# Causal mask of an attention block: from a mask product on TensorE to a multiply of the exponentials on VectorE

### What is the reference?

```python
q, k = _rope(q), _rope(k)                      # x: (8, 2048, 1024) f32, 8 heads of 128
s = jnp.einsum('bihd,bjhd->bhij', q, k) / D_HEAD
mask = (i < j)
s = s - 1e30 * mask
p = jax.nn.softmax(s, axis=-1)
o = jnp.einsum('bhij,bjhd->bihd', p, v)
r = jnp.einsum('bihd,hdm->bim', o, w_ao)
...
x = x + attn(layernorm(x))
x = x + ffn(layernorm(x))   # silu(x w1) * (x w3) @ w2, shared expert + top 2 of 8
```

### Which lines change?

In a diagonal step the masked triangle of 128 by 128 was put into the scores by a second product (identity times a triangle of -1e30) on top of the score product. That product goes. The triangle now holds ones and zeros, and VectorE multiplies the first 128 columns of the step's exponentials by it, in place; the product with V of the step waits for this. VectorE's multiply is the first thing that it does for a step, ahead of the division at a chunk's end and of the rotary products.

```diff
-    tri = np.where(r[:, None] > r[None, :], NEG, 0.0)
+    tri = np.where(r[:, None] > r[None, :], 0.0, 1.0)
...
     def pe_score(e, h, s, qc, kt):
...
-        diag = kt >= 4 * qc
-        sbk = ps[4 + k % 2]
-        mm = e.matmul(sbk[:, c0:512], qk_s(h, 1)[:, kt * 128:(kt + 1) * 128],
-                      qk_s(h, 0)[:, qc * 512 + c0:(qc + 1) * 512], start=True, stop=True)
-        if diag:
-            mm = e.matmul(sbk[:, c0:c0 + 128], identb, trimask, start=False, stop=True, skip_group_check=True)
-        mm.then_inc(sc_pe, 1)
+        e.matmul(ps[4 + k % 2][:, c0:512], qk_s(h, 1)[:, kt * 128:(kt + 1) * 128],
+                 qk_s(h, 0)[:, qc * 512 + c0:(qc + 1) * 512], start=True, stop=True).then_inc(sc_pe, 1)
     def pe_pv(e, h, s, qc, kt):
...
         e.wait_ge(ex_act, k + 1)
+        if kt >= 4 * qc:
+            e.wait_ge(tri_dve, 16 * h + 4 * qc + kt - 4 * qc + 1)
...
+    def dve_tri(e, h, s, qc, kt):
+        k = 40 * h + s
+        c0 = 128 * (kt - 4 * qc)
+        e.wait_ge(ex_act, k + 1)
+        d = pt[k % 4][:, c0:c0 + 128]
+        e.tensor_mul(d, d, trimask).then_inc(tri_dve, 1)
...
             for s, qc, kt in steps(h):
+                if kt >= 4 * qc:
+                    dve_tri(e, h, s, qc, kt)
                 if kt == 4 * qc + 3:
                     dve_oev(e, 4 * h + qc)
```

More of the change, by code:

```diff
@@ L232, in build_nc @@
     ex_act = sem("ex_act")
+    tri_dve = sem("tri_dve")
     pv_pe = sem("pv_pe")
```

### What does the profiler show before the change?

How to read it: one execution, slowest core, us unless ns; L and a number is a source line. 1 busy time by engine, 2 the same in 40 slices (tenths; PEclk the granted TensorE clock), 3 DMA queues, 4 the chain that set the end, 5 groups by cost and what they waited for, 6 DMA issues and landing times.

```text
span 1971.6 us, 30247 instructions; the slowest of 8 cores (1918.2 to 1971.6 us)
## 1 busy us (share of the span) xinstructions
PE 1705.4 (87%) x9704; PEld 826.4 (42%) x9704; DVE 497.3 (25%) x1012; ACT 507.5 (26%) x784; POOL 766.5 (39%) x827
## 2 busy tenths in 40 slices
PE   4878888886589999887799899898989899898996
PEld 2434444443234444433344444344444444343443
DVE  3334343332123332311112112121212112121111
ACT  3536666664112221100111111111111111111110
POOL 2255554441001110232145455354545455454553
PEclk9989999998789999998899999899999999999998
DMA  9999999999999999997662945748284854848112
GB/s 201 182 132 123 112 111 111 112 112 148 196 165 159 162 186 124 117 76 58 190 130 33 246 76 139 171 123 198 46 237 84 230 89 118 190 106 215 34 33 33
DMA packets 105954, 261.47 MB, mean 133 GB/s; under 512 B 55904, under 2 KB 56032, under 8 KB 103728
## 3 DMA queue, kind: packets, MB, share of 16 engines
q0 software_dynamic: 90912, 229.10, 70.0%
q1 hardware_dynamic: 14896, 30.45, 5.5%
HBM read 860.68 MB, written 109.39 MB: 492 GB/s over the span
## 4 chain that ended last, share of the span: by engine, by line
PE 54%; DMA 23%; issue 7%; another core or an unknown queue 6%; DVE 3%; ACT 3%; POOL 3%; DVEq 0%; POOLq 0%; SPq 0%; ACTq 0%
PE ps L590 13%; PE ps L589 12%; PE ps L617 12%; DMA w2v<-w,wvo 8%; DMA out<-xr 7%; DMA w13s<-w13b,wvo 5%; PE ps L485 4%; PE ps L528 3%; ACT al L1058 2%; PE ps L513 2%; PE ps L600 2%; DMA ot<-x 2%; PE ps L659 1%; POOL w2v L367 1%
## 5 line engine op out<-in xcount | busy, mean ns | idle before, releaser
L589 PE MATMUL ps<-w13s,xr 128*128 128x512 bf16 x1248 | 475.8, 381 | 24.2 <-DMA w13s<-w13b,wvo 17.9
L590 PE MATMUL ps<-w13s,xr 128*128 128x512 bf16 x1248 | 474.6, 380 | 1.2 <-issue 1.2
L617 PE MATMUL ps<-w2v,al 128*128 128x512 bf16 x1760 | 407.7, 389 | 78.0 <-DMA w2v<-w,wvo 48.7
L367 POOL DMA_INDIRECT w2v<-w,wvo x312 | 311.5, 998 | 184.2 <-issue 68.1
L812 DVE TENSOR_TENSOR al<-ps,al 128x512 bf16<-128x512 f32 x220 | 152.1, 691 | 684.5 <-ACT al L1066 586.1
L1066 ACT ACTIVATE al<-ps 128x512 bf16<-128x512 f32 x220 | 131.3, 597 | 748.7 <-PE ps L590 572.2
L617 PEld LDWEIGHTS ps<-w2v,al 128*128 128x128 bf16 x1760 | 170.5, 99 | 304.0 <-issue 117.3
L589 PE MATMUL ps<-w13s,al 128*128 128x512 bf16 x512 | 201.4, 393 | 23.4 <-DMA w13s<-w 23.4
L1058 ACT ACTIVATE al<-ps,negm 128x512 bf16<-128x512 f32 (+1 forms) x320 | 188.5, 622 | 71.6 <-PE ps L513 29.5
L590 PE MATMUL ps<-w13s,al 128*128 128x512 bf16 x512 | 200.8, 392 | 0.0
L589 PEld LDWEIGHTS ps<-w13s,xr 128*128 128x128 bf16 x1248 | 122.8, 98 | 155.2 <-issue 28.4
(11 more groups left out here) (122 smaller groups left out, 1396.0 us busy)
## 6 DMA issues: line engine op xcount, KB each, us to landing
w13b<-w POOLq DMA_DIRECT2D x32, 2048.0 KB
ot<-x SPq DMA_DIRECT2D x16, 512.0 KB, 30.9
xr<-x SPq DMA_DIRECT2D x16, 512.0 KB, 14.3
w13s<-w POOLq DMA_DIRECT2D x4, 2048.0 KB, 72.9
out<-xr SPq DMA_DIRECT2D x16, 512.0 KB, 15.5
out<-al POOLq DMA_DIRECT2D x16, 512.0 KB
w2v<-w,wvo POOLq DMA_INDIRECT x312
w2v<-w POOLq DMA_DIRECT2D x8, 512.0 KB, 79.3
```

Source lines behind the costliest of these rows:

```text
L367: e.indirect_dma_start(out=w2_s[:, j * 2048:(j + 1) * 2048], out_offset=None, in_=w2_d[0:NE * 1024, :], in_offset=bass.IndirectOffsetOnAxi ...
L589: e.matmul(ps[cc % 2], xs[:, kc * 128:(kc + 1) * 128], w13[:, w:w + 512], start=kc == 0, stop=kc == KC - 1)
L590: mm = e.matmul(ps[4 + cc % 2], xs[:, kc * 128:(kc + 1) * 128], w13[:, w + 512:w + 1024], start=kc == 0, stop=kc == KC - 1)
L617: mm = e.matmul(ps[6 + hf], eoT[n % 2][:, hc * 128:(hc + 1) * 128], w2_s[:, w:w + 512], start=hc == 0, stop=hc == 15)
```

### What were the times without the change?

| | |
|---|---|
| median of 3 runs | 1952.97 us |
| the profiled execution, its time | 1973.16 us |
| its span on the slowest core (core 5) | 1971.6 us |
| spans of the 8 cores | 1918.2 to 1971.6 us |
| busy: TensorE, VectorE, ScalarE, GpSimd | 87%, 25%, 26%, 39% |

### What was expected?

TensorE and ScalarE were taken to bound attention, DMA what follows; attention's slip of about 5 us would be absorbed by the wait for weights, summing to about zero: 1953.5 us, range 1949.5 to 1959.

### Did it help?

Change in run time: +1.3%.

The changed kernel takes 1985.3 us against 1954.7 us before (medians of four runs each); the ratio is 1.013, with a 95% interval of 1.008 to 1.019.

What follows compares the result with a forecast made beforehand.

Steps and rivals of the forecast that it cites:

- What limits the stage behind attention: After attention: the shared expert's first weights, landing 48 to 98 us after issue, set the pace; TensorE stands 23.4 us.
- What the mask products cost TensorE: In attention: 128 pipelined products of 222 ns hold TensorE for only 6 to 7 us, not 28.
- The size of attention's slip: At attention's end: 0 to 12 us later, about 5 expected.
- The hand-off: In 44 steps without projection work: 0.15 us of new wait each, about 7 us, with 2 us saved.
- the wait in VectorE's queue: In 84 steps with projection work: multiplies mostly hidden, some 4 us saved, some 5 us lost behind rotary products.
- That the slip would be given back whole: After attention: later loads land at the same time, the 23.4 us wait shrinks by attention's slip; sum about zero.
- The backlog at 432 us: In the DMA queue: about 30 us (47.5 less 17) ahead of the first shared load.
- The counter-case: In attention: multiplies held up 0.3 us in all 128 steps and more, about 1965 us; chance 0.18 slower by over 0.2%.

Runs made afterwards that it cites:

- early feed: Two weight conversions issued earlier, the last two of the rotary stage dropped: ratio to before 0.9984 on the changed kernel, 1.0000 on the kernel before.

### Why was the prediction wrong?

Forecast were 1953.5 us and no change worth measuring; measured were 1985.3 us against 1954.7, a ratio of 1.013 (1.008 to 1.019). The main cause: TensorE's product with V had to wait for a multiply at the back of VectorE's queue, which lengthened attention by 35 us (338.0 to 373.4 us); attention also paces the weight conversions that GpSimd sends to DMA, so DMA stood idle for about 32 us of it (core 5), and the stages behind, which are bound by DMA (its share is 1.00 to 1.01 between 466 and 830 us on core 5 in both kernels), came later. The numbers that show it: with 128 multiplies that TensorE does not wait for, attention is 339.5 us and the ratio 1.000; with the same long attention as the change and two of the conversions issued earlier the ratio is 0.998 (0.993 to 1.004); that early issue alone, on the kernel before, gives 1.000 (0.996 to 1.004).

**What limits the stage behind attention: right.** The prediction read that the shared expert's first weights, not the end of attention, set when it gets going. The 23.4 us that TensorE stood for them on the slowest core are gone after the change, as the slip of attention ran into them; on the mean of the cores 19.7 us became 0.2.

**What the mask products cost TensorE: right in kind.** It took the 128 products for 6 to 7 us of its time and not for the 28 us that their group shows, since the next score starts 0.05 us after one. No run took them away alone, but it can be read in steps in which TensorE waits for no multiply and a mask product fell away: steps 2 and 19 of a head became 0.06 and 0.05 us shorter.

**The size of attention's slip: wrong, the first failed step.** The prediction said 0 to 12 us, "about 5", with "some 5 us behind rotary products". Measured are 35 us.

The hand-off it priced well. Where nothing is ahead of it the multiply takes 0.225 us, and where exponential, multiply and product with V follow each other directly (the last four steps of a head), two steps are 0.26 us longer and two 0.02 us: 0.14 us on the mean with the mask product's 0.05 us already taken off, against its 0.15 without that.

What it mis-sized is the wait in VectorE's queue, in the steps with projection work, where it set 4 us saved against 5 us lost. Of the 35 us 26 arose there. In each of the first seven heads three steps (3, 9 and 21) take 1.07, 1.05 and 1.09 us more, together 3.2 of the 4.2 us that such a head takes more: 22 of the 35 us. Ahead of the multiply stand two rotary products of 0.69 us, or one and a copy of 0.42 us, and these can start only when ScalarE has copied the projection, which it does just before the exponential in question. So they do not fill a gap, they begin when the multiply is about to be due: it starts 0.85 to 0.91 us after its exponential has ended, against 0.10 us where nothing is ahead. That order could be read from the program, and the lengths from the trace of the kernel before (the rotary product's 0.69 us).

A fourth step (22) takes 0.43 us more, 3 of the 35 us, by something that the prediction did not have at all: its multiply begins during a sum on GpSimd and takes 0.84 us instead of 0.225. It also starts late, behind rotary products and a maximum, but by an estimate from these lengths it would, at 0.225 us, still have released TensorE 0.2 us before the product with V was due at the pace of the kernel before.

Three runs bear on this. The same multiplies at the same places, which TensorE does not wait for: VectorE 36.5 us busier, attention 339.5 us, time 0.9998 of before (0.995 to 1.005); so VectorE's load, or a multiply stretched by GpSimd, costs nothing measurable as long as TensorE does not wait for it. The four steps' masks back on TensorE: attention 355.3 us, so a quarter of the multiplies (steps 3, 9, 21 and 22) carried half of the slip, though others were then held in their place (step 23 by 0.46 us, its multiply 0.98 us long). Those four multiplies ahead of the rotary products: attention 363.9 us and 1.0045 (1.0008 to 1.0082); steps 3, 9 and 21 fall by 0.7 to 0.8 us and half of it comes back in other steps, as the pushed-back products then delay the next multiply.

**That the slip would be given back whole: wrong, the second failed step.** The prediction said that "the queue has its backlog", so "later issues land at the same time". The backlog at 432 us was real (a load of about 17 us landed 47.5 us after its issue), but it was taken as fixed. The conversions in front of those loads are issued by GpSimd between its rotary sums, so they come at attention's pace: two per head, one per 21.8 us before and per 23.9 us after (heads of 43.5 and 47.7 us). A conversion occupies the queue for 19.1 us (the mean distance of eleven landings between 253 and 463 us, in the kernel before with the early feed). So the backlog was shrinking before the change too, and at the new pace it is used up before attention ends: DMA's share between 400 and 466 us falls from 1.00 to 0.69 on core 5. The last of the loads landed at 537 us on core 5, and at up to 547 us on others, against 529 to 532 us, and the routed experts started 16 us later. With two conversions issued ahead, the share stays at 0.97, that last load lands at about 515 us on core 5, and on cores 4 to 7 the routed experts start at 953.7 us, as they do on the same chip in the kernel whose multiplies TensorE does not wait for, with its short attention (953.7 us).

**The counter-case.** As the strongest way to be wrong the prediction named multiplies held up in VectorE's queue, "0.3 us in all 128 steps and more", and priced it at 1965 us. The slip was of that size, by fewer and longer waits. The price was 12 us, and 16 to 18 us are found at the start of the routed experts, but that nearness is luck: the price is near what is left if 23.4 us of waiting absorb their own length and no more, and with the conversions issued earlier a slip of the same 35 us left nothing there. What passed through was the idle time of DMA.

**What stays open.** From the first routed product to the end, the changed kernel took 8 us longer in its first profile (990.3 against 982.1 us) and 7 us in the second (989.7 against 983.0 us for the kernel before with early feed). With the four multiplies moved forward or their masks put back it was 977.8 and 980.6 us. The early feed did not take it away in its profile: 992.7 us on cores 4 to 7, against 986.7 on the same chip in the kernel whose multiplies TensorE does not wait for. So what the feed is shown to repair is the start of the routed experts; that its time shows no loss at all leaves, by its interval, room for some 7 us. TensorE's clock was granted at the lower of its two levels for more of that stage (88 against 64 us, mean of the cores after 1000 us, first profile; 79 against 69 in the second pair), and it is the same code; no run tells what sets this.

Of the 35 us, 5.5 us lie in the last head on core 5, which has no rotary work. There the clock was at its lower level (1.2 GHz) for 10 to 17 us after the change and for 0 to 3 us before. With the mask on TensorE the last head took 33.4 us with none of it, 34.4 with 3.4 us, and 35.2 with 6.8 us (the last in the kernel before with the early feed). By an estimate from these, 0.26 to 0.3 us for each us at the lower level (17 us of it on core 5), 4.4 to 5 of the 5.5 us would be the clock and the rest the hand-off; whether the waits brought the clock down was not tried.

### What carries over to other kernels?

Work moved to an idle engine is not off the path if a busy engine must wait for it: read what stands ahead of it in that engine's queue at that very moment, and when that work can start; 25% busy says nothing of it. And before a slip is called absorbed by a later wait for DMA, look at who issues the transfers ahead of that wait: if the slipping stage paces them, the queue empties and the slip passes through. Issuing two transfers earlier took away a loss of 1.2 to 1.3% here with the long attention and gained nothing without it.

### What did the hardware show that was not expected?

A multiply of two SBUF operands on VectorE that begins during a sum on GpSimd ends only when that sum has ended. Core 7 of the changed kernel, timeline: rotary product (its first operand in PSUM), GpSimd's sum, then the multiply.

```profile
299.52 0.68 DVE L764 TENSOR_TENSOR al<-ps,al 128x512 f32<-128x512 f32 x1
300.35 1.27 POOL L319 TENSOR_TENSOR al<-al 128x512 bf16<-128x512 f32 x1 [0.69 <-DVE al L764]
301.01 0.69 DVE L791 TENSOR_TENSOR al<-al,cb 128x128 bf16<-128x128 bf16 x1 [0.81 <-ACT al L1065]
```

It takes 0.69 us instead of 0.225 and ends 0.08 us after GpSimd's sum. In the first seven heads of core 5, 21 multiplies are stretched in this way, to between 267 and 842 ns, and each ends 80 to 85 ns after the sum during which it began. The Trainium skill, "SBUF — State Buffer", section "Who interferes with whom", has this as a rule: "A DVE instruction with two SBUF inputs contends with a GpSimd instruction that reads SBUF", over a port pair that it calls an exclusive lock; with at most one SBUF input, outside the modes that use both ports, it does not. The trace agrees: the 128 rotary products, which have one operand in PSUM, take 679 to 693 ns on core 5, also the 55 of them that overlap a GpSimd instruction of two operands. Here most of the stretching was hidden: TensorE waited also for the stretched multiply of step 20 (686 ns), but that step is no longer than before (1285 against 1309 ns), and step 8 by 15 ns. Only step 22 (842 ns) lost by it.
